# Bounding the outstanding indirect transfers of GpSimd by semaphores per choice and per half

## What was changed

Each indirect transfer of `send` waits until all earlier ones of the same choice (`w`) have landed, each one of `step_b` until those of the same half (`k`) of all earlier tiles have. So at most two are outstanding of a kind. The semaphores count by choice and by half (two each) in place of by buffer (six each), and everyone who waits for a buffer now waits for both. Data, buffers and the order of the work stay.

```diff
+def sent_through(eng, sems, p):
+    if p >= 0:
+        for w in range(2):
+            eng.wait_ge(sems[w], 16 * 3 * (p + 1))
...
+def tiles_with(k, g):
+    return sum(chunks(t) > k for t in range(g + 1))
...
-        max_out, max_in, sent = sems("max_out"), sems("max_in", 4), sems("sent", 6)
+        max_out, max_in, sent = sems("max_out"), sems("max_in", 4), sems("sent", 2)
...
-        xs_in, ws_in, ye_out = sems("xs_in", 6), sems("ws_in", 6), sems("ye_out", RESULTS)
+        xs_in, ws_in, ye_out = sems("xs_in", 6), sems("ws_in", 6), sems("ye_out", 2)
...
-            for p in range(EARLY_PAIRS - 6, EARLY_PAIRS):
-                after_dma(sp, sent, p, 6)
+            sent_through(sp, sent, EARLY_PAIRS - 1)
...
             def scattered_below(stop):
-                for i in range(RESULTS):
-                    last = stop - 1 - (stop - 1 - i) % RESULTS
-                    sp.wait_ge(ye_out[i], 16 * blocks_to(last, chunks(last) - 1, RESULTS))
+                for k in range(2):
+                    sp.wait_ge(ye_out[k], 16 * tiles_with(k, stop - 1))
...
             def payload(p):
-                after_dma(act, sent, p - 6, 6)
+                sent_through(act, sent, p - 6)
...
             def after_scatters(g):
                 if g >= 0:
-                    dve.wait_ge(ye_out[g % RESULTS], 16 * blocks_to(g, chunks(g) - 1, RESULTS))
+                    for k in range(chunks(g)):
+                        dve.wait_ge(ye_out[k], 16 * tiles_with(k, g))
...
             def send(p, k, choices=(0, 1)):
                 for w in choices:
+                    if 3 * p + k:
+                        pool.wait_ge(sent[w], 16 * (3 * p + k))
                     pool.indirect_dma_start(
                         sorted_d[:, :], bass.IndirectOffsetOnAxis(ap=slot[p % 6][:, 2 * k + w:2 * k + w + 1], axis=0),
-                        pay[p % 6][:, k, :], None).then_inc(sent[p % 6], 16)
+                        pay[p % 6][:, k, :], None).then_inc(sent[w], 16)
...
                     for k in range(chunks(fin)):
+                        if fin:
+                            pool.wait_ge(ye_out[k], 16 * tiles_with(k, fin - 1))
                         pool.indirect_dma_start(expert_d[:, :], bass.IndirectOffsetOnAxis(ap=dest[fin % DESTS][:, k:k + 1], axis=0),
                                                 ye[fin % RESULTS][:, k, :], None, bounds_check=2 * TOKENS - 1, oob_is_err=False
-                                                ).then_inc(ye_out[fin % RESULTS], 16)
+                                                ).then_inc(ye_out[k], 16)
```

More of the change, by code:

```diff
@@ L509, in _ @@
                     sp.wait_ge(plan_made, 3)
-                    for p in range(PAIRS - 6, PAIRS):
-                        after_dma(sp, sent, p, 6)
+                    sent_through(sp, sent, PAIRS - 1)
                     sp.wait_ge(pads_sent, 16)
@@ L1234, in choices @@
                 dve.wait_ge(d_topi, p + 1)
-                after_dma(dve, sent, p - 6, 6)
+                sent_through(dve, sent, p - 6)
                 dve.tensor_copy(pay[p % 6][:, :, D + 1:D + 3], topi[:, :, 0:2]).then_inc(d_topf, 1)
@@ L1643, in tokid @@
             def tokid(p):
-                after_dma(pool, sent, p - 6, 6)
+                sent_through(pool, sent, p - 6)
                 pool.tensor_copy(pay[p % 6][:, :, D], tok[:, p * TILES:(p + 1) * TILES]).then_inc(p_tok, 1)
```

## What the kernel has to compute

```python
h = tok_ref(x, ...)                         # patches -> 128 features
h = concatenate([h, txt], axis=1)
h = h + attn_ref(layernorm(h), ...)         # 8 heads, then a layer norm
h = h + ffn_ref(layernorm(h), ...)

def ffn_ref(x, router_w, w1, b1, w2, b2, gamma, beta):
    logits = xf @ router_w                  # 6144 x 8 experts
    gate_vals, idx = top_k(logits, 2)
    gates = softmax(gate_vals)
    for e in range(8):
        y = layernorm(xf + relu(xf @ w1[e] + b1[e]) @ w2[e] + b2[e], gamma[e], beta[e])
        out = out + where(idx == e, gates, 0).sum(-1)[:, None] * y
```

## Baseline

| what | value |
|---|---|
| time, median of 3 | 540.53 us (540.35 to 542.25) |
| the profiled execution's own time | 542.96 us |
| its span | 541.2 us |
| PE busy | 481.9 us (89%) |
| DVE busy | 444.3 us (82%) |
| ACT busy | 344.4 us (64%) |
| POOL (GpSimd) busy | 307.6 us (57%) |
| chain that ended last | PE 41%, issue 19%, DVE 18%, POOL 13%, ACT 5%, DMA 2% |

### One profiled run, no edit

The page is one execution under the profiler, slowest core; times in us unless marked ns, Lnnn a source line. Parts: engine busy times, 40 slices in busy tenths (PEclk is TensorE's granted clock), DMA queues, the critical chain, the costliest instruction groups (busy, mean ns, idle before and its releaser), DMA issues.

```text
span 541.2 us, 15647 instructions
## 1 busy us (share of the span) xinstructions
PE 481.9 (89%) x4764; PEld 389.7 (72%) x4764; DVE 444.3 (82%) x1768; ACT 344.4 (64%) x793; POOL 307.6 (57%) x447
## 2 busy tenths in 40 slices
PE   4888999999989999989999899999999999999700
PEld 3766667767656666667666689999899999999700
DVE  5975877997777698978887669989998888888897
ACT  5566567776756777657676564875565676666562
POOL 3541021557784376575786768777776555545420
PEclk9999999999899999989999999999999999999955
DMA  5257744447153442632421495888999899999599
GB/s 165 58 165 218 187 121 109 106 100 186 49 174 111 92 133 82 151 106 77 129 68 30 150 303 166 280 252 252 278 330 323 257 308 308 299 314 322 165 329 255
DMA packets 75076, 101.59 MB, mean 188 GB/s; under 512 B 10750, under 2 KB 58785, under 8 KB 74994
## 3 DMA queue, kind: packets, MB, share of 16 engines
q1 hardware_dynamic: 54114, 77.61, 49.0%
q0 software_dynamic: 6416, 12.93, 6.7%
q10 hardware_dynamic: 14464, 10.06, 6.1%
HBM read 74.40 MB, written 32.38 MB: 197 GB/s over the span
## 4 chain that ended last, share of the span: by engine, by line
PE 41%; issue 19%; DVE 18%; POOL 13%; ACT 5%; DMA 2%; ACTq 1%; SPq 1%; POOLq 0%; DVEq 0%
PE sbk L953 11%; POOL sorted_d L1653 6%; PE avb L965 6%; PE mbk L965 5%; PE sbk L795 2%; PE mbk L828 2%; PE avb L870 2%; PE sbk L855 2%; PE avb L873 1%; PE avb L768 1%; POOL rs L1639 1%; PE mbk L943 1%; PE gen L768 1%; POOL kept L1630 1%; PE gen L776 1%
## 5 line engine op out<-in xcount | busy, mean ns | idle before, releaser
L1653 POOL DMA_INDIRECT sorted_d<-pay,slot x96 | 96.8, 1009 | 36.0 <-issue 25.7
L1156 DVE TENSOR_REDUCE mx<-mbk 128x4 f32<-128x768 f32 x96 | 91.1, 949 | 29.4 <-PE mbk L828 28.9
L1667 POOL DMA_INDIRECT expert_d<-pexs,dest x70 | 70.1, 1001 | 42.6 <-DVE pexs L1455 25.5
L633 ACT ACTIVATE pexs<-sbk 128x768 f32<-128x768 f32 x96 | 77.5, 807 | 23.6 <-PE sbk L855 22.1
L675 ACT ACTIVATE pexs<-sbk,stk 128x256 f32<-128x256 f32 (+1 forms) x152 | 59.7, 456 | 13.5 <-PE sbk L953 12.5
L953 PE MATMUL sbk<-pexs,stk 128*128 128x256 f32 (+1 forms) x304 | 67.0, 363 | 0.3 <-issue 0.2
L953 PEld LDWEIGHTS sbk<-pexs,stk 128*128 128x128 f32 x304 | 52.0, 190 | 5.7 <-issue 0.7
L1667 POOL DMA_INDIRECT expert_d<-xT,dest x33 | 32.9, 996 | 21.4 <-issue 10.7
L1616 POOL TENSOR_TENSOR kept<-h,lnb 128x384 f32<-128x384 f32 x16 | 16.0, 1000 | 49.4 <-DVE h L1131 49.2
L768 PE MATMUL avb<-ident 128*128 128x128 f32 x246 | 37.5, 294 | 0.0
L828 PE MATMUL mbk<-stk 48*64 48x192 f16 (+1 forms) x512 | 33.3, 253 | 4.5 <-DVE mx L1156 2.5
(11 more groups left out here) (255 smaller groups left out, 1175.0 us busy)
## 6 DMA issues: line engine op xcount, KB each, us to landing
stk<-pack_d SPq DMA_DIRECT2D x38, 706.5 KB
pexs<-pack_d SPq DMA_DIRECT2D x18, 706.5 KB
stack_d<-kq ACTq DMA_DIRECT2D x48, 192.0 KB, 2.4
stk<-stack_d SPq DMA_DIRECT2D x64, 144.0 KB, 3.3
xn<-sorted_d SPq DMA_DIRECT2D x47, 132.0 KB
pack_d<-in_w SPq DMA_DIRECT2D x16, 256.0 KB
xin<-in_xp SPq DMA_DIRECT2D x16, 128.0 KB, 3.3
h<-in_txt SPq DMA_DIRECT2D x16, 128.0 KB, 3.0
```

Source lines behind the costliest of these rows:

```text
L633: act.activation(pex[p % 2][m][:, :, :], sbk[:, :, 0:COLS], ACT.Exp, scale=0.25).then_inc(a_pex, 1)
L1156: dve.tensor_reduce(dst, mbk[:, :, 0:COLS].rearrange("p h (c s) -> p h c s", c=2), AX.X, ALU.max).then_inc(d_mx, 1)
L1653: pool.indirect_dma_start(sorted_d[:, :], bass.IndirectOffsetOnAxis(ap=slot[p % 6][:, 2 * k + w:2 * k + w + 1], axis=0), pay[p % 6][:, k, ...
L1667: pool.indirect_dma_start(expert_d[:, :], bass.IndirectOffsetOnAxis(ap=dest[fin % DESTS][:, k:k + 1], axis=0), ye[fin % RESULTS][:, k, :], ...
```

## Forecast, written ahead of the run

It took GpSimd's chain of waits to matter in the first stage and PE to set the pace in the second; 540.5 + 2 = 542.3 us, the second stage counted as nothing, range 540.0 to 547.5.

## Measured

The edit cost 20.0% of the run time.

The changed kernel took 649.88 us (median of ten runs, 644.88 to 660.05) against 541.34 us before: a ratio of 1.2001, 95% interval 1.1949 to 1.2053, or 108.5 us more. The profiled execution of it is one of its slower ones, 662.58 us with a span of 660.8 us; the ratio leaves such runs out, and its times are read for where they lie.

The account below looks back on a forecast made before the run.

Parts of the forecast that it names:

- the second stage costs nothing: Scatters of results, 400 to 520 us: last landing 3.3 us, a full tile every 3.7 us, so nothing counted.
- 2 us of idle time and six buffers absorb the stall: Results' scatters: behind a one-block tile the next first half comes after 1.3 us; idle time absorbs it, six result buffers beside.
- The first stage: Sends of sorted rows, 200 to 325 us: stalls of GpSimd there can reach the end; about 2 us with extra waits.
- Four close places at 0.9 us: Back-to-back sends, 240 to 325 us: same choice again after 2.54 us against a 3.4 us landing; 3.5 us in all.
- half of it absorbed: First stage: PE still has some 7% idle time, so only half of the 3.5 us was expected to reach the end.
- the waits themselves add only tenths: Extra semaphore waits ahead of almost every scatter: expected to add a few tenths of a us.
- The slower case that was named: Both stages: landings under load over 3.6 us as a rule; ends near 550 us; slower outcome as a whole given 0.38.
- the pairs of sends: First stage, in the slower outcome near 550 us: each pair of sends stalls if landings take over 3.6 us.
- the mixed tiles: Second stage, in the slower outcome near 550 us: 24 tiles, 3.0 us apart on average, fall behind as well.

## Afterwards

### Why the prediction was wrong

The prediction was 542.3 us with a range up to 547.5; the kernel took 649.88 us, 108.5 us over the 541.34 us before. The main cause of the measured slowdown: in the second stage each tile's scatter waits until that of the tile before has landed, while a landing takes 4.6 us in the median because loads of weights of 706.5 KB run beside it. A tile then costs a landing plus some 0.8 us to the next issue, 5.07 us in place of 3.40; over 56 tiles that is 93 of the 119.6 us by which the profiled executions differ. Another 28 us lie ahead of the first scatter of results, from the same kind of wait in the first stage. With the results' scatters alone changed the kernel took 619.39 us, 79.7 us more; with the sends of the first stage alone 576.86 us, 36.5 us more. The two sum to 116 us, against 108.5 for both together; with one run each, the 8 us between are not clear of the spread.

- **That the second stage costs nothing: the step that failed.** I held one landing of 3.3 us, the last scatter's, against the 3.7 us from one full tile to the next. That failed twice. The 3.3 us is a misreading: 523.6 us is when SyncE's wait for this landing started, not when it ended. The landing came at 524.84 us, 4.6 us after its issue at 520.26, and in the stage itself landings already took 4.8 us in the median before the change. And the next scatter starts some 0.8 us after the landing that it waits for, which I left out; even 3.3 + 0.8 us is more than 3.7, and than the 3.4 us that a tile took on average. With 4.6 + 0.8 = 5.4 us the chain is seen to be too slow by 2 us a tile; measured were 1.7. That the landings are long because of the loads is shown: with the loads nearly all left out they fell from 4.8 to 2.4 us in the kernel before and to 2.1 to 2.3 us in the quiet part of the changed one, and the change's cost fell from 108.5 to 49.4 us.
- **That 2 us of idle time and six buffers absorb the stall.** Buffers absorb a stall that comes once. This one comes with every tile and so is a rate: with 5.15 us for a tile against 3.4, six buffers are full after some 12 scattered tiles (an estimate: 6 x 3.4 / 1.75), and then VectorE waits for landings, 39.0 and 21.3 us in the two largest groups of its waits.
- **The first stage: right mechanism, wrong size.** Four close places at 0.9 us (3.6 us, written as 3.5), half of it absorbed, gave 2 us; with the sends alone changed the kernel took 36.5 us more. Three things were missing. The median landing of 3.4 us hid the long ones: the chain of the changed kernel shows 7.46, 6.62 and 6.38 us where SyncE copies an expert's weights from DRAM to DRAM, and the kernel before has landings of up to 5.6 us among those whose time its trace tells. The some 0.8 us from a landing to the next start were left out here too: 3.4 + 0.8 us is more than the 3.6 us between ordinary sends, so more than four places are short, and GpSimd waited in 20, 37.8 us in all. And no half of it was absorbed: with the sends alone changed GpSimd waited 34.0 us for landings, about what the kernel lost. A stalled send also holds GpSimd's small operations of the next pairs (VectorE waited 22.1 us for one kind of them, 5.8 us before). That the copies cause these long landings is read from their being in flight at the same time; no run took them away. What TensorE's lower clock in this stage adds (0.92 against 0.99) is not separated either.
- **That the waits themselves add only tenths.** The waits as such do not explain the loss. With as many waits ahead of the scatters, but one more transfer outstanding in each chain, the kernel took 545.8 us, 5.5 us over the 540.34 of the kernel before beside it (ratio 1.0117, 1.0062 to 1.0171). The cost is the depth. How these 5.5 us divide between waits still left (13.5 us of GpSimd's in the second stage, mostly off the path, for its chain that ended last holds three landings of results only) and instructions stays open.
- **The slower case that was named.** It had the right condition, landings over 3.6 us as a rule, and that condition already held in the trace of the kernel before, at 4.8 us. But its time was near 550 us, a twelfth of the way: beside the pairs of sends it priced only the mixed tiles and let the lag end with them.

The Trainium skill, DMA: Bandwidth & Descriptors, Anatomy of one DMA (the GpSimd path), gives about 2.0 us fixed plus bytes over 436 GB/s for one transfer. As an estimate that is 2.15 us for the 64 KB of one scatter; the trace agrees where nothing else moves, 2.13 to 2.27 us. The Trainium skill, DMA: Bandwidth & Descriptors, SWDGE vs HWDGE vs iDMA, says that GpSimd's and SyncE's transfers sit in different queues of the same 16 engines, which take turns between them; the doubled landing beside a load of weights agrees with that. No run here shows the turns themselves.

### What to carry to other kernels

A wait for the landing of the transfer just before turns the landing from a latency into a rate: compare the landing, plus the way to the next issue, with the time between two such transfers, not with the slack or the number of buffers. Take the landing from the stretch where the chain will run, under the load that runs there, and look at its longest too, not only its median. Where a wait gives the time of a landing, its end does so and not its start: a view that lists first and last starts has to be read together with the durations beside them. One more transfer in flight in each chain gave back 103 of 108 us here.

### What the runs showed of the hardware

- An indirect scatter of 128 rows of 512 bytes landed 2.13 to 2.33 us after its issue when little else moved. Beside loads of 706.5 KB it took 4.6 us in the median of the changed kernel's chain (2.17 to 6.50) and 4.8 us in the kernel before. Three scatters of rows of 528 bytes took 6.4 to 7.5 us among copies from DRAM to DRAM.
- From a landing to the start of the scatter that waited for it 0.85 us passed when the waiting scatter was the tile's first (533.72 to 534.57 us in the run without the weights' loads) and 0.76 us when it was its second (509.42 to 510.18 us in the changed kernel).
- The DMA engines were not full when this happened: their share was 0.66 of the changed kernel's stage, against 0.90 of the stage before, where landings as long held neither GpSimd nor VectorE, because nobody there waited for them one by one.
